# Tridiagonalisation, last 127 steps: another order on VectorE, with v and the low part on other engines

### What is the reference?

```python
def _L2_gnn_ref(features, A, W1, b1, W2, b2):
    deg = jnp.sum(A, axis=0) + jnp.sum(A, axis=1) - jnp.diagonal(A)
    d_inv_sqrt = jnp.where(deg > 0, jax.lax.rsqrt(deg), 0.0)
    L_norm = d_inv_sqrt[:, None] * (jnp.diag(deg) - A) * d_inv_sqrt[None, :]
    _, U = jnp.linalg.eigh(L_norm)
    agg = jnp.einsum('mn,bnd->bmd', U.T, features)
    h = jax.nn.relu(agg @ W1 + b1)
    return jnp.einsum('nm,bmd->bnd', U, h @ W2 + b2)
```

### What does the change do?

For the last 127 steps only. On VectorE the reciprocal goes ahead of the sign, and the half root ahead of the excess. v (`v_col`) and `x_low` go from ScalarE to VectorE, `v_low` from VectorE to GpSimd. The sum over the products goes ahead of the scales, the inverses behind `QX`, and `second` behind `x_low`.

```diff
--- before.py
+++ after.py
@@ -230,6 +230,9 @@
                     e.wait_ge(h_nb, n)
                     e.tensor_scalar(NG[:, 1, n:n + 1], ALS, nEp[:, n:n + 1], nEp[:, n:n + 1], ALU.add, ALU.mult).then_inc(h_den, 1)
                 e.wait_ge(h_rec, n)
+                if not by_rows(ph):
+                    e.wait_ge(h_am, FIRST + n)
+                    e.tensor_scalar(v_low[:, h], a_low[:, h], RN, RC, ALU.mult, ALU.mult).then_inc(h_low, 1)
                 if by_rows(ph):
                     e.wait_ge(h_am, 2 * n - 1)
                     e.tensor_scalar(v_low[:, h], a_low[:, h], RN, RC, ALU.mult, ALU.mult).then_inc(h_am, 1)
@@ -291,15 +294,6 @@
                 else:
                     e.wait_ge(h_dot, n)
                     e.activation(ROOT, square[:, 0:1], ACT.Sqrt, bias=tiny[:, :]).then_inc(h_root, 1)
-                    if n > 1:
-                        e.wait_ge(h_v, j)
-                        e.wait_ge(h_w, j)
-                    e.wait_ge(h_nb, n)
-                    e.activation(v_col[:, ph:T], eye[:, ph:T, n], ACT.Identity, scale=nEp[:, n:n + 1],
-                                 bias=PW[:, ph, 0, 0:1]).then_inc(h_qs, 1)
-                    e.wait_ge(h_qx, 2 * n - FIRST)
-                    e.activation(x_low[:, ph:T], QX[:, par, ph:T, 0], ACT.Identity, scale=RM,
-                                 bias=nudge[:, n + 1 - ph * P:n + 2 - ph * P]).then_inc(h_qs, 1)
                 if last:
                     e.wait_ge(h_lt, 2 * blk + 1)
                     e.activation(lrow[:, 0, ph_next(n) * P:], lbank[0][0:2 * NBLK, ph_next(n) * P:], ACT.Copy, scale=-2.0).then_inc(h_lca, 1)
@@ -429,32 +423,22 @@
             e.wait_ge(s_X0, 10)
             e.wait_ge(h_keep, 1)
             e.tensor_scalar(PW[:, :, 0, 0], x_low[:, :], -1.0, None, ALU.mult).then_inc(h_a, 1)
-            def sign(e, n, alpha):
+            def norm(e, n, alpha, aa, NB):
                 e.wait_ge(h_al, n)
+                e.reciprocal(RA, aa).then_inc(h_off, 1)
                 e.tensor_scalar(SGN, alpha, 0.0, -0.5, ALU.is_lt, ALU.add).then_inc(h_sgn, 1)
-
-            def excess(e, n, aa):
-                e.reciprocal(RA, aa).then_inc(h_off, 1)
                 e.wait_ge(h_root, rooted(n))
+                e.wait_ge(h_sgn, 2 * n - 1)
+                e.tensor_tensor(HALF, ROOT, SGN, ALU.mult).then_inc(h_sgn, 1)
                 e.wait_ge(h_off, 2 * n - 1)
                 e.scalar_tensor_tensor(out=OFF, in0=ROOT, scalar=ROOT, in1=RA, op0=ALU.mult, op1=ALU.mult).then_inc(h_off, 1)
-
-            def norm(e, n, NB):
-                e.wait_ge(h_sgn, 2 * n - 1)
-                e.tensor_tensor(HALF, ROOT, SGN, ALU.mult).then_inc(h_sgn, 1)
+                e.wait_ge(h_sgn, 2 * n)
                 e.wait_ge(h_off, 2 * n)
-                e.wait_ge(h_sgn, 2 * n)
                 e.scalar_tensor_tensor(out=NB, in0=OFF, scalar=3.0, in1=HALF, op0=ALU.subtract, op1=ALU.mult).then_inc(h_nb, 1)
 
             def scales(e, n, alpha, NB):
-                e.wait_ge(h_nb, n)
                 e.scalar_tensor_tensor(out=NG[:, 1, n:n + 1], in0=alpha, scalar=NB, in1=NB, op0=ALU.add,
                                        op1=ALU.mult).then_inc(h_den, 1)
-
-            def lows(e, n, h):
-                e.wait_ge(h_am, FIRST + n)
-                e.wait_ge(h_rec, n)
-                e.tensor_scalar(v_low[:, h], a_low[:, h], RN, RC, ALU.mult, ALU.mult).then_inc(h_low, 1)
 
             def second(e, n, h, par, NB):
                 e.scalar_tensor_tensor(out=QX[:, par, h, 1], in0=QX[:, par, h, 2], scalar=NB, in1=QX[:, par, h, 0],
@@ -486,18 +470,19 @@
                             e.wait_ge(h_prod, parts(n) - x)
                             e.tensor_reduce(corr[:, x, h], take[:, x], AX.X, ALU.add).then_inc(h_corr, 1)
                 else:
-                    sign(e, n, alpha)
-                    excess(e, n, pick[:, 0:1])
-                    norm(e, n, NB)
+                    norm(e, n, alpha, pick[:, 0:1], NB)
                     if k:
                         e.wait_ge(h_t, turned(n))
                         e.tensor_tensor(both[:, :, 0], halves(k)[:, :, :, 1:1 + k],
                                         PW[:, ph, ::-1, 1:1 + k].unsqueeze(1).to_broadcast([P, 2, 2, k]), ALU.mult).then_inc(h_prod, 1)
-                    scales(e, n, alpha, NB)
+                    e.wait_ge(h_v, j)
+                    e.wait_ge(h_nb, n)
+                    e.scalar_tensor_tensor(out=v_col[:, h], in0=eye[:, h, n], scalar=NB, in1=PW[:, h, 0, 0], op0=ALU.mult,
+                                           op1=ALU.add).then_inc(h_qs, 1)
                     if k:
                         e.wait_ge(h_prod, parts(n))
                         e.tensor_reduce(corr[:, :, h], take, AX.X, ALU.add).then_inc(h_corr, 1)
-                    inverses(e, n)
+                    scales(e, n, alpha, NB)
                 e.wait_ge(h_q, n)
                 if k:
                     e.wait_ge(h_corr, parts(n))
@@ -505,15 +490,12 @@
                                            in1=now, op0=ALU.mult, op1=ALU.add).then_inc(h_qx, 1)
                 else:
                     e.tensor_copy(QX[:, par, h, 0:3:2], now).then_inc(h_qx, 1)
+                inverses(e, n)
                 if not by_rows(ph):
                     e.wait_ge(h_rec, n)
                     e.tensor_scalar(RM, below[:, ph, n:n + 1], RN, None, ALU.mult).then_inc(h_qx, 1)
-                if by_rows(ph):
-                    inverses(e, n)
                 e.wait_ge(h_qx, n if by_rows(ph) else 2 * n - FIRST - 1)
                 e.wait_ge(h_nb, n)
-                if not by_rows(ph):
-                    second(e, n, h, par, NB)
                 if by_rows(ph):
                     e.wait_ge(h_rec, n)
                     e.scalar_tensor_tensor(out=x_low[:, h], in0=QX[:, par, h, 0], scalar=RN, in1=below[:, h, n], op0=ALU.mult,
@@ -526,7 +508,10 @@
                     e.wait_ge(h_low, 2 * n)
                     e.wait_ge(h_am, 2 * n)
                 else:
-                    lows(e, n, h)
+                    e.wait_ge(h_qx, 2 * n - FIRST)
+                    e.scalar_tensor_tensor(out=x_low[:, h], in0=QX[:, par, h, 0], scalar=RM,
+                                           in1=nudge[:, n + 1 - ph * P:n + 2 - ph * P], op0=ALU.mult, op1=ALU.add).then_inc(h_qs, 1)
+                    second(e, n, h, par, NB)
                     e.wait_ge(h_qs, 2 * n)
                 e.wait_ge(h_vq, n)
                 if not by_rows(ph):
```

### What did one profiled run look like?

How to read it: one execution, slowest core, us unless ns; L and a number is a source line. 1 busy time by engine, 2 the same in 40 slices (tenths; PEclk the granted TensorE clock), 3 DMA queues, 4 the chain that set the end, 5 groups by cost and what they waited for, 6 DMA issues and landing times. The chain is left out here.

```text
span 4871.9 us, 89987 instructions
## 1 busy us (share of the span) xinstructions
PE 3810.9 (78%) x27514; PEld 2547.0 (52%) x27514; DVE 3226.9 (66%) x13802; ACT 1267.9 (26%) x4340; POOL 1296.9 (27%) x5439
## 2 busy tenths in 40 slices
PE   6549999999999999999999998999100006778887
PEld 2248888877777666666664444444000004445554
DVE  3555555555555555567778999999999982236665
ACT  1212222222222232333332212222000000117776
POOL 0025555556566666663331000000000000000000
PEclk8769999999999999999999999999555558999999
DMA  1000000000000000000000000000000000000000
GB/s 37 25 21 2 2 2 2 2 2 2 2 2 2 2 1 2 2 2 1 1 1 1 1 0 0 1 1 1 0 0 0 0 8 0 3 2 8 9 9 12
DMA packets 29966, 20.66 MB, mean 4 GB/s; under 512 B 2673, under 2 KB 28785, under 8 KB 29553
## 3 DMA queue, kind: packets, MB, share of 16 engines
q1 hardware_dynamic: 29552, 15.80, 1.1%
HBM read 11.61 MB, written 4.19 MB: 3 GB/s over the span
## 5 line engine op out<-in xcount | busy, mean ns | idle before, releaser
L314 PE MATMUL bank<-below,ones 128*128 128x320 f32 (+2 forms) x1274 | 517.7, 488 | 0.0
L203 PEld LDWEIGHTS bank<-QX,v_col 128*128 128x128 f32 x2550 | 323.4, 189 | 311.6 <-DVE QX L504 293.3
L908 PE MATMUL bank<-junk,fm 128*128 128x512 f32 x1024 | 460.3, 592 | 0.0
L1937 PE MATMUL bank<-stats,ones 128*128 128x1 f32 x2 | 0.6, 347 | 565.4 <-DVE stats L1265 565.4
L203 PE MATMUL bank<-PW 128*128 128x128 f32 (+13 forms) x2978 | 437.3, 281 | 1.2 <-DVE PW L534 0.4
L203 PE MATMUL bank<-QX,v_col 128*128 128x128 f32 x2550 | 413.1, 292 | 20.3 <-ACT v_col L289 5.4
L203 PEld LDWEIGHTS bank<-PW 128*128 128x128 f32 x2978 | 381.6, 190 | 48.8 <-DVE PW L534 44.4
L203 PE MATMUL bank<-sc,ones 128*128 128x128 f32 x1532 | 333.1, 299 | 34.6 <-ACT arena L276 24.0
L331 PE MATMUL bank<-X,arena 128*2 128x128 f32 x7392 | 320.4, 274 | 21.1 <-DVE X L551 8.0
L478 DVE RECIPROCAL sc<-bank 128x1 f32<-128x1 f32 x383 | 64.5, 169 | 395.0 <-PE bank L203 395.0
L908 PEld LDWEIGHTS bank<-junk,fm 128*128 128x128 f32 x1024 | 194.6, 190 | 244.9 <-issue 244.9
(11 more groups left out here) (475 smaller groups left out, 8902.5 us busy)
## 6 DMA issues: line engine op xcount, KB each, us to landing
xs<-in_x SPq DMA_DIRECT2D x32, 256.0 KB, 2.9
out_dram<-arena SPq DMA_DIRECT2D x16, 256.0 KB, 2.3
adj<-in_adj SPq DMA_DIRECT2D x1, 1024.0 KB, 5.7
junk<-in_level_masks SPq DMA_DIRECT2D x1, 896.0 KB, 4.5
arena<-in_L_gnn_alpha_train SPq DMA_DIRECT2D x1, 256.0 KB, 2.6
arena<-in_L_gnn_b SPq DMA_DIRECT2D x4, 64.0 KB, 5.3
arena<-in_L_gnn_W SPq DMA_DIRECT2D x1, 192.0 KB, 2.3
w1raw<-in_L_gnn_W SPq DMA_DIRECT2D x1, 128.0 KB, 5.0
```

Source lines behind the costliest of these rows:

```text
L203: return e.matmul(o, weights, m, **kw)
L314: e.matmul(bank[7][:, 0:width], ones[:, :], below[:, 0, 0:width], start=True, stop=True)
L908: mm = e.matmul(bank[4 + k][:, :], hN[:, k, t, :], BT[:, t, :], start=False, stop=(t == T - 1))
L1937: e.matmul(bc[:, 0:1], ones[:, :], stats[:, 0:1], start=True, stop=True).then_inc(s_lm, 1)
```

### How long did it take before?

| | us |
|---|---|
| median of three runs | 4876.49 |
| the profiled execution, its time | 4874.1 |
| its span | 4871.9 |
| busy in the whole span: PE / DVE / ACT / POOL | 3810.9 / 3226.9 / 1267.9 / 1296.9 |
| the last 127 steps in the span | about 2183 to 2604 |
| there, 127 x v on ScalarE (L298), each | 0.387 |
| there, 127 x x_low on ScalarE (L301), each | 0.387 |
| there, 127 x v_low on VectorE (L457), each | 0.266 |
| in one of the steps, of which rows 2 show a part: RM (L510) starts, lasts | 2400.58, 0.21 |
| in the same step: the dots start on PE, last | 2400.73, 0.48 |
| VectorE idle before L534 in the 127 steps, in all, ended by PE / by ACT L301 | 23.1 / 1.1 |

### Did it help?

The kernel now needs 0.59% more time.

The kernel after takes 4905.95 us (median of five runs, 4899.01 to 4915.61) against 4876.49, a ratio of 1.0059 with a 95% interval of 1.0047 to 1.0071: 29 us slower. The profiled execution has a span of 4903.9 us. Busy time hardly tells it: VectorE 3248.9 us (3226.9 before), GpSimd 1342.9 (1296.9), ScalarE 1171.2 (1267.9).

A forecast was written before the change was run, and what follows sets the result against it. One chain sets each of the last 127 steps: TensorE's scalars, VectorE's norm, scaled vectors, TensorE's dots, the new column, TensorE again. Only the column's delay counted: 127 x 0.06 = 7.6 us, so 4884 us, range 4870 to 4896.

The forecast's parts named there:

- one term of 0.06 us a step: In the last 127 steps, the new column at L534 starts 0.06 us later, 2401.36, behind VectorE's x_low; 7.6 us in all.
- the longer way to x_low: Branch through scales, inverses and RM to x_low: x_low ends near 2401.29 instead of 2401.21, an estimate.
- The norm's new order counts nothing: Front of VectorE's norm: half root and excess only swap, whichever runs last still ends near 2402.96; nothing counted.
- QX hardly moves, so the dots start as before: Behind the norm: v is ready 0.25 us sooner on VectorE, but the dots also want QX, so their start gains little.
- The scales start 0.25 us later, and x_low follows RM at once: On VectorE: scales start at 2400.36, inverses at 2400.61, RM ends at 2401.04, x_low costs about 0.22 us.
- The low part on GpSimd costs nothing: v_low on GpSimd, about 0.26 us behind the inverses, ends earlier and costs nothing.
- L534 lets TensorE begin the next step: End of the step's chain: the new column at L534 comes last, then TensorE again; a step takes about 3.2 us.

### Why the prediction named the right sign and a quarter of the size

The forecast was 4884 us, 7.6 us slower, from one term of 0.06 us a step; the kernel took 4905.95, outside the range of 4870 to 4896. The largest chance, 0.46, stood on a change within 0.2%; it was 0.59%. In a step, v and QX are the operands of the dots; the scales lead through their inverses and RM to x_low; the new column needs the dots and x_low. Ratios are to the kernel before.

Main cause: the change put more into the two queues through which each of the last 127 steps runs. On VectorE v went ahead of the scales, on which x_low hangs, and x_low came with two waits in front of it that earlier waits of VectorE already imply: the new column came 0.155 us later a step, 19.5 us in all. On GpSimd the low part went ahead of a copy that TensorE waits for: another 0.094 us, 11.8 in all. The change with the copy put ahead of the low part ran at 1.0035 instead of 1.0059, 12 us sooner; with the copy early, the two waits left out and v back on ScalarE it ran at 1.0001. That v's place in the queue costs by itself is shown by the kernel before with v alone moved to VectorE: 1.0050, 24 us slower. The sign was right by the mechanism that the forecast named, the longer way to x_low; what made the rest, the late start of x_low behind RM and the copy, it had put at nothing.

- **The norm's new order counts nothing.** Held: from its first instruction to the norm 0.741 us in the mean, before 0.757, 2 us in all.
- **QX hardly moves, so the dots start as before.** Failed, though the time of the change does not show it. QX came 0.06 us later in the mean (0.73 behind the norm for 0.67), and the dots too; as x_low was later still, the dots ended 0.32 us ahead of the column, where it had been 0.23. As many instructions stand ahead of QX as before, since the inverses moved behind it, but v, in the place of the scales, started at 0.27 where they had started at 0.22. v on VectorE is ready sooner, but that is worth nothing where QX decides, and v's place is paid by all behind it: with v alone on VectorE, and the inverses still ahead of QX, QX came 0.19 us later. ScalarE's 0.39 us for v had been hidden.
- **The scales start 0.25 us later, and x_low follows RM at once.** The mechanism was right, the size was off. The scales came 0.28 us later in the step that was read and 0.32 in the mean, yet RM ended about 0.25 later in the mean, as forecast. But x_low started 0.13 us behind the end of RM (0.14 in the mean), where 0.03 had been counted, and these 0.10 us are what the term missed: the column came 0.155 us later in the mean, not 0.06, which is 19.5 us. With two implied waits ahead of x_low left out it started 0.04 behind, and the column came 0.08 us sooner. The forecast let the column follow 0.07 us behind x_low's end, where the rows before have 0.09 (2401.21 to 2401.30); in the kernel after it was 0.07 in the mean, so this did not hurt.
- **The low part on GpSimd costs nothing.** Failed, though its own end was early: it took 0.344 us for the 0.26 counted, and still ended 0.16 us ahead of x_low in the mean. What was not looked at is what stands behind it in GpSimd's queue: the scaled row, the pivot's copy, and the copy of the unit vector that TensorE needs to begin the next step. In the mean that copy ended 0.25 us behind the start of the column where it used to end 0.14 ahead of it, and cost 0.094 us a step. Alone, on the kernel before, the same move ran at 1.0007 (0.9997 to 1.0017): it takes the late inverses to make it cost.
- **L534 lets TensorE begin the next step.** True before, not after: with the column 0.08 us sooner (the two waits left out) TensorE began the next step at 2.10 us behind the norm for 2.09, and the time stayed at 1.0059.

Two further readings bear on the queues. In the kernel after, the copy, whose own wait was for matrix products of much earlier in the step, started 1.64 us behind the norm, and 0.08 behind it once it was put ahead in GpSimd's queue. The Trainium skill's page "PSUM — Partial Sum Buffer", section "Engine vs sequencer instructions", says that the queues of ScalarE, VectorE and GpSimd are strictly first in, first out. The trace agrees.

In the kernel after, the sum over the products starts 0.13 us behind the start of v, which lasts 0.22, while RM, which needs the inverses, starts 0.04 behind their end. By these rows an instruction that nobody waits for still costs its place of about 0.13 us; v alone, with a wait of its own in front, cost QX the 0.19 us above. The Trainium skill's page "Perfetto Trace Analysis", section "DVE / Act Engine Instruction", says that the end which the profile shows is the write's acknowledgement, while the next instruction may begin its reads as soon as the execution ends. The trace agrees.

What stays open: the remaining 17 us of the change (29 less the copy's 12) came back in one run, with v back on ScalarE and the two waits out. How they divide was read from the traces alone: without the waits the column is 0.08 of its 0.155 us sooner, and then the dots, late by 0.06 us with QX, hold the rest. No run had only v put back, and the parts need not add up: v alone, moved in the kernel before, cost 24 us, more than these 17.

### What carries over to other kernels?

Where a step runs through one engine's queue, price an added instruction by its place there and by the waits in front of it, not by how soon its own result is ready: a slower engine that works beside the queue is free as long as another operand is later. Before an instruction goes ahead in any queue, look for the last one behind it that another engine waits for, even if that engine's bracket in the profile names somebody else. And when a branch is shortened, look which of the branches that meet there is then the last: in the kernel before, the dots and x_low both ended at 2401.21 and the copy at 2401.25, so little was to be had from any one of them.

### What was not expected of the hardware?

A wait can be an entry of its own in VectorE's queue. The profile of the kernel after lists the wait ahead of x_low (line 511) as such, 127 times, 50 ns each (the view of one source line: engine, operation, count, min/median/max ns, first and last start):

```profile
L511 DVEq EVENT_SEMAPHORE  x127: 49/50/50, 2190.0 to 2638.3; - x127
```

With the two implied waits left out the profile lists no such entry there, and x_low starts 0.25 us behind the start of RM where it started 0.35 (medians), though both waits had long been satisfied. So the two waits together cost about 0.10 us, twice the time that the profile gives the entry. And the low part itself took 0.344 us on GpSimd, where VectorE took 0.266 (means of 127).
